# Adding the attention mask on TensorE inside the score banks, with maximum and subtraction on VectorE

**Trace summary.** One profiled execution on the slowest core, in us unless ns is written; L12 is line 12 of the kernel. 1 busy time (PEld: TensorE's weight loads), 2 busy tenths in 40 slices (PEclk: granted clock), 3 DMA queues, 4 the chain that ended last, 5 costly groups with the idle time before them and its releaser, 6 DMA issues. The chain is left out here.

```text
span 4586.3 us, 92383 instructions
## 1 busy us (share of the span) xinstructions
PE 3159.7 (69%) x32492; PEld 2436.4 (53%) x32500; DVE 3030.9 (66%) x7793; ACT 2066.3 (45%) x4418; POOL 1920.2 (42%) x1853
## 2 busy tenths in 40 slices
PE   5997178882111399999999740795999299943895
PEld 3776046651111277777777530573777277732553
DVE  5997866666777466666666550123999699956565
ACT  3664045552334366666666410342666166621331
POOL 3554122211110255555545237453655255557442
PEclk9998578885555699999999855897999699965997
DMA  3000000008990100000000101224000000011225
GB/s 70 12 11 5 0 15 9 9 5 158 155 144 0 27 6 6 6 7 6 6 6 4 44 14 53 64 72 107 13 10 8 3 1 0 0 54 49 60 66 147
DMA packets 248041, 164.35 MB, mean 36 GB/s; under 512 B 37446, under 2 KB 231882, under 8 KB 247242
## 3 DMA queue, kind: packets, MB, share of 16 engines
q1 hardware_dynamic: 222794, 121.77, 14.3%
q0 software_dynamic: 16640, 34.37, 2.2%
q10 hardware_dynamic: 8320, 4.19, 0.3%
HBM read 70.22 MB, written 90.05 MB: 35 GB/s over the span
## 5 line engine op out<-in xcount | busy, mean ns | idle before, releaser
L1110 PE MATMUL l1f_psum<-ident_bf,l1f_hidden_ints 128*128 128x128 bf16 x256 | 30.2, 312 | 292.0 <-DVE l1f_hidden_ints L1055 292.0
L1314 POOL TENSOR_TENSOR l2x_probs<-l2x_gated,l2x_recip 128x1024 f32<-128x1024 f32 x64 | 121.7, 1901 | 192.3 <-DVE l2x_recip L1441 192.3
L2532 POOL DMA_INDIRECT regions_out<-l3e_answers,l3e_answer_row x136 | 135.3, 995 | 158.0 <-DVE l3e_answers L2664 154.4
L393 POOL TENSOR_TENSOR l1x_rstd<-l1x_var_eps,minus_half 128x1 f32<-128x1 f32 x64 | 37.2, 582 | 386.3 <-DVE l1x_var_eps L644 386.3
L1110 PEld LDWEIGHTS l1f_psum<-ident_bf,l1f_hidden_ints 128*128 128x128 bf16 x256 | 26.0, 145 | 300.6 <-DVE l1f_hidden_ints L1055 300.6
L406 POOL TENSOR_TENSOR l3a_probs<-l3a_probs,l3a_negmax 128x1024 f32<-128x1024 f32 x64 | 121.6, 1900 | 152.8 <-DVE l3a_negmax L624 152.8
L406 POOL TENSOR_TENSOR l0x_probs<-l0x_probs,l0x_negmax 128x1024 f32<-128x1024 f32 x64 | 121.6, 1900 | 151.3 <-DVE l0x_negmax L624 151.3
L406 POOL TENSOR_TENSOR l3x_probs<-l3x_probs,l3x_negmax 128x1024 f32<-128x1024 f32 x64 | 121.6, 1900 | 151.1 <-DVE l3x_negmax L624 151.1
L1407 DVE TENSOR_SCALAR l2x_relation<-l2x_relation,l2x_floor_phase 128x512 f32<-128x512 f32 x64 | 37.0, 579 | 216.7 <-POOL l2x_relation L1299 216.7
L1578 PE MATMUL l2x_psum<-l2x_inputs_T,l2x_wkT 128*128 128x128 f32 x1024 | 144.3, 287 | 47.9 <-DVE l2x_queries_T L1380 47.9
L2133 POOL DMA_INDIRECT rows_out<-l2f_answers,l2f_answer_row x128 | 122.5, 957 | 130.2 <-DVE l2f_answers L2231 83.1
(11 more groups left out here) (516 smaller groups left out, 11881.2 us busy)
## 6 DMA issues: line engine op xcount, KB each, us to landing
regions_in<-zeros SPq DMA_DIRECT2D x1, 33800.0 KB, 257.9
l3e_rows<-regions_in SPq DMA_DIRECT2D x136, 65.0 KB
rows_in<-zeros SPq DMA_DIRECT2D x1, 8320.0 KB, 59.6
l2f_rows<-rows_in SPq DMA_DIRECT2D x32, 260.0 KB, 2.7
rows_out<-zeros SPq DMA_DIRECT2D x1, 8192.0 KB, 85.7
l2f_send<-rows_out SPq DMA_DIRECT2D x16, 512.0 KB, 7.3
l3e_back<-regions_out SPq DMA_DIRECT2D x16, 512.0 KB, 8.8
l0x_context_in<-ctx SPq DMA_DIRECT2D x32, 128.0 KB, 2.2
```

Source lines behind the costliest of these rows:

```text
L1110: last = nc.tensor.transpose(turned[:, P * c:P * c + P], hidden_ints[:, b, s, P * c:P * c + P], g.ident_bf[:, :])
L1314: nc.gpsimd.tensor_tensor(probs[:, s, :].rearrange("p (j k) -> p j k", k=SEQ), gated[:, s, :].rearrange("p (j k) -> p j k", k=SEQ), bcast( ...
L2532: pool.indirect_dma_start(rows_out[:, :], bass.IndirectOffsetOnAxis(answer_row[:, b, :], 0), answers[:, b, :], None).then_inc(answers_sent ...
```

**Timings so far.**

- median time of 3 runs: 4591.45 us (4583.52 to 4592.57)
- profiled execution: 4588.06 us, span 4586.3 us
- busy over the span: PE 69%, DVE 66%, ACT 45%, POOL 42%
- first attention, DVE's steady work: 42.81 to about 420 us
- load of the key mask: issued at 23.06 us; first DVE instruction behind it at 38.78 us
- DVE passes over the scores, first attention: 1225 ns (mask) and 1201 ns (maximum)
- the same, second attention: 1225 ns (maximum) and 1208 ns (subtraction)
- DVE's normalization of a tile, second attention: 345 ns
- bias product on PE, 128 columns, bf16: 221 ns
- two filling products of 512 columns, bf16: 0.60 us at full clock

**Reference program.**

```python
# first attention: x + L0(layernorm(x), ctx), 16 heads of 8
q, k, v = split(query @ Wq.T + bq), split(ctx @ Wk.T + bk), split(ctx @ Wv.T + bv)
scores = einsum('bhqd,bhkd->bhqk', q, k) / sqrt(8)
scores = where(key_mask[:, None, None, :] == 0, -1e30, scores)
out = merge(einsum('bhqk,bhkd->bhqd', softmax(scores), v)) @ Wo.T + bo
...
# last attention: h = layernorm(x, scale, shift), queries, keys and values all of h
scores = where(arange(t)[:, None] < arange(t)[None, :], -inf, einsum('bqhd,bkhd->bhqk', q, k))
attn = softmax(scores / sqrt(8))
```

**Modification.** In the first and the last attention the masks come into the score banks on PE: a bf16 product per bank, started before the score products, puts the mask there, and the score products add to it. The first attention's mask is loaded as one row for each of the two sequences in a tile; it was spread over all partitions before. Both phases then take the path without a mask on DVE, POOL subtracts nothing, and both calls drop their two filling products. The third call with a mask (l3x) and the call without one (l1x) are as they were.

```diff
--- before.py
+++ after.py
@@ -294,11 +294,12 @@
 
 
 def attention_phase(nc, name, g, wq=None, bq=None, wk=None, bk=None, wv=None, bv=None, wo=None, bo=None,
-                    context=None, key_mask=None, score_mask=None, ln_scale=None, ln_shift=None, dense=(0, 0)):
+                    context=None, key_mask=None, score_mask=None, ln_scale=None, ln_shift=None, dense=(0, 0), causal=None):
     tiles = g.tiles
     own = context is None
     affine = ln_scale is not None
-    masked = key_mask is not None or score_mask is not None
+    masked = score_mask is not None
+    added = key_mask is not None or causal is not None
     scale = HD ** -0.5
     ph = Phase(nc, name)
     sb, sem = ph.sb, ph.sem
@@ -328,10 +329,15 @@
         mask_rows = sb("mask_rows", [P, SEQ])
         loads += [(mask_rows[SEQ * s:SEQ * s + SEQ, :], score_mask) for s in range(PAIR)]
     if key_mask is not None:
-        mask_int = sb("mask_int", [P, tiles, SEQ], I32)
-        mask_add = sb("mask_add", [P, tiles, SEQ])
-        loads += [(mask_int[SEQ * s:SEQ * s + SEQ, :, :], bass.AP(key_mask.tensor, key_mask.offset + SEQ * s, [[0, SEQ], [P, tiles], [1, SEQ]]))
+        mask_int = sb("mask_int", [SEQ, tiles, SEQ], I32)
+        mask_bf = sb("mask_bf", [SEQ, tiles, SEQ], BF16)
+        loads += [(mask_int[32 * s:32 * s + 1, :, :], bass.AP(key_mask.tensor, key_mask.offset + SEQ * s, [[0, 1], [P, tiles], [1, SEQ]]))
                   for s in range(PAIR)]
+    if added:
+        own_rows = sb("own_rows", [SEQ, PAIR, SEQ], BF16)
+    if causal is not None:
+        causal_rows, causal_bf = sb("causal_rows", [SEQ, SEQ]), sb("causal_bf", [SEQ, SEQ], BF16)
+        loads += [(causal_rows[:, :], causal)]
 
     stats, mean_var = sb("stats", [P, 2, 6]), sb("mean_var", [P, 2, 2])
     var_eps, rstd, pause = sb("var_eps", [P, 2]), sb("rstd", [P, 2]), sb("pause", [P, 1])
@@ -424,6 +430,8 @@
                 nc.tensor.matmul(input_bank[0:1, 0:P], bv_col[:, 0:1], woT[:, :], start=True, stop=True).then_inc(bias_summed, 1)
             if bo is not None:
                 pe.wait_ge(bias_ready, 1)
+            if added:
+                pe.wait_ge(mask_ready, 3)
 
             def turn_inputs(tile):
                 wait_tile(pe, normed_ready, tile)
@@ -451,13 +459,21 @@
                 wait_tile(pe, tile_done, tile, 4)
                 for n in range(dense[0]):
                     nc.tensor.matmul(psum[:, n % 2, :], g.ones_bf[:, :], bcast(g.ones_bf[:, :], [(0, 4), (1, P)]), start=True, stop=True)
+                for r in range(HEADS // GROUP):
+                    if key_mask is not None:
+                        nc.tensor.matmul(psum[:, r, 0:GROUP * SEQ], own_rows[:, :, :].rearrange("p q k -> p (q k)"),
+                                         bcast(mask_bf[:, bass.ds(tile.t, 1), :].rearrange("p a k -> p (a k)"), [(0, GROUP), (1, SEQ)]),
+                                         start=True, stop=False, skip_group_check=True)
+                    if causal is not None:
+                        nc.tensor.matmul(psum[:, r, 0:GROUP * SEQ], own_rows[:, :, :].rearrange("p q k -> p (q k)"),
+                                         bcast(causal_bf[:, :], [(0, GROUP), (1, SEQ)]), start=True, stop=False, skip_group_check=True)
                 for q in range(PAIR):
                     for r in range(HEADS // GROUP):
                         rows = slice(32 * r, 32 * r + 32)
                         last = nc.tensor.matmul(psum[SEQ * q:SEQ * q + SEQ, r, 0:GROUP * SEQ],
                                                 queries_T[rows, s, SEQ * q:SEQ * q + SEQ],
                                                 keys_block[rows, s, q, :, :].rearrange("p a b -> p (a b)"),
-                                                start=True, stop=True)
+                                                start=not added, stop=True, skip_group_check=added)
                 last.then_inc(scores_ready, 1)
 
             def turn_probs(tile):
@@ -590,7 +606,17 @@
             if bq is not None:
                 nc.vector.tensor_scalar(bq_scaled[:, :], bq_col[:, :], scale, None, ALU.mult).then_inc(columns_ready, 1)
             if key_mask is not None:
-                nc.vector.tensor_scalar(mask_add[:, :, :], mask_int[:, :, :], 0.0, MASKED, ALU.is_equal, ALU.mult).then_inc(mask_ready, 1)
+                nc.vector.memset(own_rows[:, :, :], 0.0)
+                nc.vector.memset(mask_bf[:, :, :], 0.0).then_inc(mask_ready, 1)
+                dve.wait_ge(mask_ready, 1)
+                for s in range(PAIR):
+                    nc.vector.memset(own_rows[32 * s:32 * s + 1, s, :], 1.0)
+                    nc.vector.tensor_scalar(mask_bf[32 * s:32 * s + 1, :, :], mask_int[32 * s:32 * s + 1, :, :], 0.0, MASKED,
+                                            ALU.is_equal, ALU.mult).then_inc(mask_ready, 1)
+            if causal is not None:
+                for s in range(PAIR):
+                    nc.vector.tensor_copy(own_rows[:, s, :], g.ident_bf[0:SEQ, 0:SEQ]).then_inc(mask_ready, 1)
+                nc.vector.tensor_copy(causal_bf[:, :], causal_rows[:, :]).then_inc(mask_ready, 1)
             if bo is not None:
                 if bv is not None:
                     dve.wait_ge(bias_summed, 1)
@@ -599,23 +625,17 @@
                     nc.vector.tensor_copy(out_bias[0:1, :], bo_row[0:1, :]).then_inc(bias_parts.step, 1)
                 bias_parts.split(nc, dve, out_bias[0:1, :])
                 nc.vector.memset(recip[:, 0, 0:1], 0.0).then_inc(bias_ready, 1)
-            if key_mask is not None:
-                dve.wait_ge(mask_ready, 1)
-
             def take_scores(tile):
                 wait_tile(dve, scores_ready, tile)
                 wait_tile(dve, probs_turned, tile, 4)
                 scores = score_banks.rearrange("p r (g k) -> p r g k", k=SEQ)
                 kept = probs[:, tile.of(4), :].rearrange("p (r g k) -> p r g k", g=GROUP, k=SEQ)
                 if masked:
-                    rows = tile_mask(tile) if key_mask is not None else mask_rows[:, :]
+                    rows = mask_rows[:, :]
                     nc.vector.tensor_tensor(kept, scores, bcast(rows, [(0, HEADS // GROUP), (0, GROUP), (1, SEQ)]), ALU.add).then_inc(masked_ready, 1)
                 else:
                     nc.vector.tensor_reduce(negmax[:, tile.of(4), :].rearrange("p (r g) -> p r g", g=GROUP), scores, X, ALU.max,
                                             negate=True).then_inc(negmax_ready, 1)
-
-            def tile_mask(tile):
-                return mask_add[:, bass.ds(tile.t, 1), :].rearrange("p a k -> p (a k)")
 
             def maxima(tile):
                 s = tile.of(4)
@@ -2738,7 +2758,7 @@
             return d[f"{layer}_{key}"]
 
         attention_phase(nc, "l0x", g, *[w("L0_xattn", k) for k in ("Wq", "bq", "Wk", "bk", "Wv", "bv", "Wo", "bo")],
-                        context=context, key_mask=key_mask, dense=(2, 0))
+                        context=context, key_mask=key_mask)
         int8_ffn_phase(nc, g, *[w("L0_ffn", k) for k in ("weight_int8", "weight_scale", "bias")])
         attention_phase(nc, "l1x", g, wo=w("L1_xattn", "Wo"), context=context, dense=(2, 2))
 
@@ -2766,8 +2786,8 @@
         normalize_phase(nc, g)
 
         attention_phase(nc, "l3a", g, wq=w("L3_ffn", "wq"), wk=w("L3_ffn", "wk"), wv=w("L3_ffn", "wv"), wo=w("L3_ffn", "wo"),
-                        bo=w("L3_ffn", "bo"), score_mask=d["const_causal"],
-                        ln_scale=w("L3_ffn", "ln1_scale"), ln_shift=w("L3_ffn", "ln1_shift"), dense=(2, 0))
+                        bo=w("L3_ffn", "bo"), causal=d["const_causal"],
+                        ln_scale=w("L3_ffn", "ln1_scale"), ln_shift=w("L3_ffn", "ln1_shift"))
         gated_experts_phase(nc, g, x_before, *[w("L3_ffn", k) for k in ("ln2_scale", "ln2_shift", "gate_w")], d["L3_ffn_w12"],
                             w("L3_ffn", "w3"),
                             {**ranking, **{k: d["const_" + k] for k in ("ids", "region_base", "work_pad_rows", "work_index")}},
```

**After the run.** Run time went up by 1.9%.

The changed kernel takes 4676.32 us (median of 4 runs, 4669.71 to 4679.62), the kernel before 4592.01 us beside it (4583.52 to 4599.75): the ratio is 1.0186, with a 95% interval of 1.0174 to 1.0198. The profiled execution has a span of 4671.3 us, where it was 4586.3.

The account below looks back on a forecast made before the run. PE and DVE, both nearly full before, were to form one waiting loop: 7.1 us a tile against 5.8, over 128 tiles 166 us more. 4591 + 166 - 10 for the start, rounded to 4745 us; range 4665 to 4850.

Parts of the forecast that it names:

- The step that DVE's work would fall to 4.4 us a tile and the tile still take longer: Changed attentions: without POOL's subtraction normalization falls from 1801 to about 345 ns, DVE's work by about 1.4 us a tile.
- The step that built the loop from the second attention: Changed attentions: output product waits for DVE's second pass, as in the second attention; loop 6.27 us, 6.49 with bias product.
- The strongest counter-case: Changed attentions: PE's output product does not wait for DVE, PE sets 5.5 us a tile, kernel about 4540 us; faster 0.05.
- The bias product: Changed attentions: it adds 0.22 us to the 6.27 us loop, giving 6.49 us a tile at full clock.
- The loss by the clock: Changed attentions: 0.5 to 0.9 us a tile, after 0.51 in the second attention, as the filling products are lost.
- The central 7.1 us: Changed attentions: likely time of a tile with loss of clock, against 5.8 before; 166 us more over 128 tiles.
- The start: Kernel start: the smaller mask load lets the first attention begin some 10 us sooner.

**Why the forecast of slower was right, and what in it was off.**

**The main cause.** The changed kernel is slower, 4676.3 against 4592.0 us, mainly because the score banks come free only after DVE's second pass over them. PE's output product shares one of those banks and waits for that, 0.69 us in a tile at full clock, and the attend products stand behind it in PE's order. DVE and PE become one serial loop of 6.29 us a tile at full clock, where a tile took 5.80 us. The two attentions have 128 tiles together. This is shown from both sides. In the kernel before, delaying this one wait to DVE's second pass, with all else kept, took it from 4587.4 to 4640.4 us. In the changed kernel, putting the output product into the bank of the attend products, which DVE's two passes over the scores do not touch, so that it need not wait for them, brought 4676.3 down to 4611.9 us (with the product itself not added to x); releasing the banks early through a copy to SBUF, with the maxima taken there and POOL's subtraction back, brought it to 4627.8 us.

**The second part is the clock.** The granted clock fell from 1.00 to 0.91 in the changed stages, so that a tile took 6.57 us on average and not 6.29: 0.28 x 128 = 36 us. Eight short bf16 products inside PE's wait put the clock back at 0.98 to 1.00 in the first attention and 0.95 in the last, and took 36.1 us off, to 4640.3 us. The sum closes within some 7 us: 0.49 x 128 = 63 for the loop, 36 for the clock, 7.6 saved at the start, 91 against the measured 84.

**The step that DVE's work would fall to 4.4 us a tile and the tile still take longer** was right. The normalization had stretched to 1801 ns beside POOL's subtraction and fell to 345 ns without it. DVE's busy share went from 97 to 67%, which is 0.67 x 6.57 = 4.4 us a tile, and in place of the freed 1.46 us stand 1.77 us of waits for PE. The trace before shows how it stretched: POOL's subtraction ran from 230.19 to 232.09 us, and the normalization, begun at 230.41, ended at 232.25.

```profile
230.19 1.90 POOL L406 TENSOR_TENSOR l0x_probs<-l0x_probs,l0x_negmax 128x1024 f32<-128x1024 f32 x1 [2.34 <-DVE l0x_negmax L624]
...
230.41 1.84 DVE L650 SCALAR_TENSOR_TENSOR l0x_normed<-x_resident,l0x_mean_var,l0x_rstd 128x128 f32<-128x128 f32 x1
```

By the Trainium skill, "SBUF — State Buffer", section "SBUF: two separate sides", a VectorE operation with two SBUF inputs and a GpSimd operation that reads SBUF contend for one shared port pair, which is an exclusive lock: whichever starts first holds it for its whole instruction. The trace agrees: the normalization began 0.22 us behind the subtraction and ended 0.16 us behind its end.

**The step that built the loop from the second attention**, where DVE already takes the maxima and subtracts from PSUM, held as well: a maximum 2.82 us ahead of the output product was forecast, and 237.32 - 234.50 = 2.82 us was measured. The strongest counter-case, that PE would not come to wait, that a tile would take 5.5 us and the kernel about 4540 us, failed on the wait that the trace shows. Its price was off too: it took PE's busy share for PE's pace. With the output product moved so that PE no longer waited, PE was busy 97.69 us of 100, a tile took 5.82 us at full clock and the kernel 4611.9 us, so even without the wait DVE's relief bought nothing. No run drops the wait with the product left where it is: by the Trainium skill, "PSUM — Partial Sum Buffer", section "PSUM bank collisions raise a hardware error", a TensorE write and a VectorE read at once in one bank and the same 32 partitions raise an error, disjoint columns or not.

**Three terms of the sum were mis-sized**, and the forecast of 4745 us was 69 us too high.
- The bias product, a short product that opens the output product, was to add 0.22 us to the loop, giving 6.49 us; the loop took 6.29. It overlaps with what follows: the rest of the output product starts 0.06 us behind it (231.09 against 231.03 us), and from its start to the reciprocal it is 233.28 - 231.03 = 2.25 us, as much as the 2.27 us without a bias product in the second attention. That is 0.2 x 128 = 26 us.
- The loss by the clock was taken as 0.5 to 0.9 us a tile, after 0.51 us in the second attention; it was 0.28. The clock was 0.91 here and 0.88 there. The central 7.1 us implied 0.61, so this is (0.61 - 0.28) x 128 = 42 us. The changed stages had been expected to do worse than the second attention, which keeps its filling products; they did better, and no run shows why.
- The start gained 7.6 us and not 10: the small mask load ends at 26.2 us where it ended at 38.8, but its preparation takes three passes (1.76, 2.22 and 2.28 us) where it took one of 2.28.

**The mask products are not the cost.** With them left out of the changed kernel a tile took 6.23 us at full clock, almost the same; but the clock fell to 0.81, and the kernel took 4704.4 us, 28 more than the changed kernel.

**What to carry to other kernels.**

When one engine's work is cut, look for the event that releases its buffers: a faster path that holds a PSUM bank for two passes can cost more than a slower one that empties it in one. Count the whole loop through both engines, with everything that stands behind the waiting instruction in program order, in a stage of the same kernel that already runs the new way. When filling products are dropped, read the granted clock of the stage before and after, and put filling where the engine waits anyway.

**What had not been expected of the hardware.**

- PE's busy share does not say what clock it is granted. At 97.69% busy the clock was 0.91 (output product in the bank of the attend products, no filling); at 87.83% busy it was 1.00 (the kernel before with the late wait, filling products kept); at 88.38% it was 0.81 (neither filling nor mask products).
- Removing four products a tile from the changed kernel made it 28 us slower, and adding eight made it 36 us faster.
- The length of the stretched normalization follows the overlap with POOL: 1801 ns in the kernel before, 1.07 us where the output product's later wait made it start 0.97 us behind POOL's subtraction (234.97 against 234.00 us in that trace), and 345 ns without that subtraction.
- With the clock below full in some tiles, the wait moves: in the changed kernel, between 150 and 350 us, PE waited for DVE in 22 of 31 tiles only, and in a tile that ran partly at the lower clock DVE waited 0.79 us for PE's scores.
